# Four-layer graph network: the order of TensorE's matmuls within a pair of edge tiles in the third layer's pass

**Profile.** The page is one execution under the profiler, slowest core; times in us unless marked ns, Lnnn a source line. Parts: engine busy times, 40 slices in busy tenths (PEclk is TensorE's granted clock), DMA queues, the critical chain, the costliest instruction groups (busy, mean ns, idle before and its releaser), DMA issues. The chain is left out here.

```text
span 3805.1 us, 53960 instructions
## 1 busy us (share of the span) xinstructions
PE 2177.9 (57%) x13884; PEld 1776.7 (47%) x13884; DVE 2604.9 (68%) x6924; ACT 945.4 (25%) x2445; POOL 2224.7 (58%) x2151
## 2 busy tenths in 40 slices
PE   5720566650004611844357655555656699999987
PEld 4510566540004510534356554555655456666655
DVE  2973888999467954487756555644545678888885
ACT  2100000000000000100446442000001367777764
POOL 0877577778316745027477772777772456565661
PEclk7555555775557855565678777777677899999997
DMA  3000233210102311027244442533331688788871
GB/s 129 8 7 22 93 101 98 64 43 3 51 20 56 65 30 43 7 76 202 57 106 107 106 106 72 162 105 105 105 105 45 203 258 242 243 243 243 242 218 35
DMA packets 298159, 401.70 MB, mean 106 GB/s; under 512 B 121253, under 2 KB 218125, under 8 KB 296461
## 3 DMA queue, kind: packets, MB, share of 16 engines
q1 hardware_dynamic: 208152, 219.12, 18.9%
q0 software_dynamic: 87456, 170.60, 16.8%
q10 hardware_dynamic: 2373, 10.00, 0.7%
HBM read 369.49 MB, written 35.15 MB: 106 GB/s over the span
## 5 line engine op out<-in xcount | busy, mean ns | idle before, releaser
L1606 DVE TENSOR_TENSOR acc<-acc,ps 128x256 f32 x832 | 350.6, 421 | 428.9 <-PE ps L1650 422.2
L1868 POOL DMA_INDIRECT G<-XLD,src_t_sb x400 | 406.0, 1015 | 268.3 <-PE ps L2178 174.6
L765 POOL DMA_INDIRECT RECD<-REC,rank_c x416 | 457.8, 1100 | 149.7 <-issue 126.6
L1513 POOL DMA_INDIRECT a_G<-H2D,src_t_sb x416 | 402.9, 969 | 188.5 <-issue 126.4
L1650 PE MATMUL ps<-a_OH,a_G 128*128 128x128 f32 x1664 | 300.3, 364 | 208.9 <-DMA a_G<-H2D,src_t_sb 202.2
L1650 PEld LDWEIGHTS ps<-a_OH,a_G 128*128 128x128 f32 x1664 | 290.9, 276 | 218.3 <-issue 210.3
L1513 POOL DMA_INDIRECT ring<-WHD,dsts_t x320 | 303.2, 948 | 140.4 <-issue 94.7
L1650 PE MATMUL ps<-HT,ring 128*128 128x128 f32 x1408 | 251.1, 356 | 150.1 <-ACT ring L1550 147.2
L1650 PEld LDWEIGHTS ps<-HT,ring 128*128 128x128 f32 x1408 | 238.8, 265 | 162.5 <-issue 153.7
L2174 PE MATMUL ps<-HT,G 128*128 128x128 f32 x1664 | 285.8, 296 | 0.2 <-DVE acc L2087 0.2
L863 PE MATMUL ps<-win_d,X 128*128 128x25 f32 x832 | 187.6, 389 | 138.8 <-DVE X L815 138.8
(11 more groups left out here) (439 smaller groups left out, 5067.7 us busy)
## 6 DMA issues: line engine op xcount, KB each, us to landing
f_XR<-XRD SPq DMA_DIRECT2D x416, 192.0 KB
f_rowb<-LRD SPq DMA_DIRECT2D x104, 256.0 KB, 4.4
sc_lka_picked<-in_src_row_dram SPq DMA_DIRECT2D x26, 512.0 KB
X<-in_src_row_dram SPq DMA_DIRECT2D x26, 512.0 KB
HT<-DLOW SPq DMA_DIRECT2D x52, 256.0 KB
sc_lka_row<-SLOW SPq DMA_DIRECT2D x34, 256.0 KB, 3.3
lk_row<-SLOW SPq DMA_DIRECT2D x30, 256.0 KB
RECD<-REC,rank_c POOLq DMA_INDIRECT x416, 2.2
```

The source lines that it names most:

```text
L765: e.indirect_dma_start(out=g.RECD[:, :], out_offset=IOA(ap=g.rank_c[:, j:j + 1], axis=0), in_=REC[:, j, :], in_offset=None).then_inc(lande ...
L1513: e.indirect_dma_start(out=G[:, s, i, :], out_offset=None, in_=table, in_offset=IOA(ap=index[:, t:t + 1], axis=0))\
L1606: e.tensor_tensor(w, w, g.ps[i % BANKS][:, 0:D].rearrange("p (h n) -> p h n", h=2), ALU.add).then_inc(added, 1)
L1868: e.indirect_dma_start(out=G[:, t % RING, :], out_offset=None, in_=g.XLD[:, :], in_offset=IOA(ap=g.src_t[:, t:t + 1], axis=0))\
```

**Timings so far.**

| | before |
|---|---|
| median of 3 runs | 3810.84 us (3804.85 to 3812.26) |
| profiled execution, its own time | 3806.86 us |
| span of the profile | 3805.1 us |
| TensorE matmul busy | 2177.9 us (57%), 13884 instructions |
| VectorE busy | 2604.9 us (68%) |
| ScalarE busy | 945.4 us (25%) |
| GpSimd busy | 2224.7 us (58%) |

**Task.**

```python
h = jnp.maximum(_layernorm(x, axis=-1), 0.0)
x_l = (h @ W_l + b_l).reshape(n, H, C)          # H = 8 heads, C = 32
x_r = (h @ W_r + b_r).reshape(n, H, C)
x_j = x_l[src]
g = jax.nn.leaky_relu(x_r[dst] + x_j, NEG_SLOPE)
alpha = jnp.einsum('ehc,hc->eh', g, att) + jnp.log(edge_attr)[:, None]
amax = jax.ops.segment_max(alpha, dst, num_segments=n)
ex = jnp.exp(alpha - amax[dst])
denom = jax.ops.segment_sum(ex, dst, num_segments=n)
alpha = ex / (denom[dst] + 1e-16)
out = jax.ops.segment_sum(x_j * alpha[..., None], dst, num_segments=n)
x = x + out.reshape(n, H * C) + bias
```

**Patch.** In each pair TensorE now takes both halves of tile a and both halves of tile a + 1, and then the denominators of a and of a + 1. The wait for the chunk's weights (`split`) moves behind the four halves. The count `gathered` still rises after each denominator. Operands, shapes, banks and the number of instructions are unchanged.

```diff
                         if a >= 4:
                             e.wait_ge(added, a - 2)
                         for n in (a, a + 1):
-                            bank = SUM[n % 4]
                             for h in range(2):
-                                e.matmul(bank[:, h * P:(h + 1) * P], lhsT=G[:, n % RING, h * P:(h + 1) * P],
+                                e.matmul(SUM[n % 4][:, h * P:(h + 1) * P], lhsT=G[:, n % RING, h * P:(h + 1) * P],
                                          rhs=OH[:, n % HR, :], start=True, stop=True)
-                            if n % CH == 0:
-                                e.wait_ge(split, n // CH + 1)
-                            e.matmul(bank[0:24, 2 * P:3 * P], lhsT=WB[:, n // CH % 2, 2 * (n % CH) + 1::2 * CH],
+                        if a % CH == 0:
+                            e.wait_ge(split, a // CH + 1)
+                        for n in (a, a + 1):
+                            e.matmul(SUM[n % 4][0:24, 2 * P:3 * P],
+                                     lhsT=WB[:, n // CH % 2, 2 * (n % CH) + 1::2 * CH],
                                      rhs=OHB[:, n % HR, :], start=True, stop=True).then_inc(gathered, 1)
```

**After the run.** The edit hardly moved the run time (-0.35%).

| | before | after |
|---|---|---|
| median, measured together | 3808.68 us (3799.85 to 3812.91, 8 runs) | 3795.61 us (3791.43 to 3801.04, 8 runs) |
| ratio | | 0.9965, 95% interval 0.9955 to 0.9976 |
| span of the profile | 3805.1 us | 3789.7 us |

A forecast was written before the change was run, and what follows sets the result against it. The prediction took TensorE as the bound, save where it waits for VectorE's softmax chain. Saving 0.16 us per pair over 208 pairs gives 33 us, of which about half, 17 us, stays: 3794 us, between 3775 and 3812.

The forecast's parts named there:

- The bound: Third layer's edge pass: TensorE, busy 97% at full clock, sets the pace, save in rounds waiting for VectorE's softmax chain.
- The seams: Between halves and denominators on TensorE: a pair falls from 1.66 to 1.47 to 1.53 us, 0.16 saved, 33 over 208 pairs.
- What reaches the end: In rounds where TensorE waits for VectorE's scans it only waits longer; about half the pairs keep their gain, 17 us.
- The way to the other side: First denominator ends about 0.5 us later, delaying ScalarE's copy and VectorE's joins; 0.1 us per pair makes 3832 us; slower 0.10.

**Why the time was right and two of its terms were not.**

In what follows a round is TensorE's work on one pair of tiles, numbered 0 to 7 in each chunk of the softmax. Rounds 0, 1, 3 and 5 end with a transpose that waits for a step of VectorE's softmax chain; 2, 4, 6 and 7 are the quiet ones. The sums z are the additions of x_r in PSUM with which a round begins.

**The bound, half right.** The prediction said that TensorE sets the pace except where it waits for VectorE's chain. It does before the change: with the transposes moved behind the sums z, so that it hardly waits, the old order took 26.61 us per chunk of eight pairs, against 27.22. The prediction then let about half of the pairs keep their gain and took the others as unchanged (an earlier TensorE only waits longer there). Half did keep it: the four quiet rounds are shorter by 0.33 us each, 1.3 us in a chunk. The other four did not stay as they were. They are longer by 0.16 to 0.32 us each, 0.9 us in a chunk. This is the step that failed.

**The seams, right in kind and half in size.** The prediction found seams, extra time where TensorE goes from the f32 halves to a denominator of 24 columns and back, and sized the saving at 0.16 us per pair, 33 us in all. The trace after has 1.34 us for a pair against 1.66, 0.32 to 0.33 us, some 68 us in all. Two terms were too small. For the first, four loads in 0.53 us were divided by four, 0.13 us each. But the last load's own length (0.19 us) lies in the 0.53, and from start to start they are (0.53 - 0.19) / 3 = 0.11 us apart. The load of the denominator started 0.65 us after the first one, where an overlapped load would have started after 0.44. The seam cost 0.21 us, not 0.13. And two denominators in a row take 0.25 us to the next load, where two apart take 0.18 each: a further 0.11 us saved, where the sum had 0 to 0.06. With a denominator of 128 columns in the old order the seams vanished, a pair took 1.11 us, and the kernel 3777.57 us against 3812.41.

The Trainium skill, in "TensorEngine Tiling (Array Packing)", section "Key Properties", says that changing the tiling mode drains TensorE. Whether a 24-column matmul between full ones is such a change, no run here shows. The traces agree with it so far as that a load behind the seam starts 0.32 instead of 0.11 us after the last one, and not with a width of 128. But the transposes of one column in f32 (the scan's last column) follow full loads after 0.11 us. So not every narrow load pays, as these rows show (changed order, with the transposes moved behind the sums z):

```profile
3312.70 0.53 PEld L2141 LDWEIGHTS ps<-f_XR,f_OTB 128*128 128x128 bf16 x5 [0.33 <-issue]
3313.25 0.08 PEld L2153 LDWEIGHTS ps<-ident,f_AF 128*1 128x1 f32 x1
3313.36 0.08 PEld L2154 LDWEIGHTS ps<-ident,f_AF 128*1 128x1 f32 x1
3313.47 0.19 PEld L2173 LDWEIGHTS ps<-HT,G 128*128 128x128 f32 x1
```

The denominator of 128 columns also reads its weights with a step of 2 elements instead of 32, and width and step weren't tried apart, so which of them makes the seam is open.

**What reaches the end, wrong in size.** The prediction kept half of the saving. Measured, 13.1 us of some 68 arrived, a fifth. This is the main cause of the outcome: TensorE and VectorE take turns at setting the pace, because TensorE's transposes for the softmax chain stand ahead of the next sums in its program. In round 1, which holds a step of the chain, VectorE works without a gap once it has begun its first operation (changed kernel, timeline of VectorE, with the sums bent at line 1982 and the scan at line 2010):

```profile
3309.60 0.16 DVE L2081 TENSOR_TENSOR f_kept<-acc,f_AL 128x3 f32<-128x3 f32 x1 [0.59 <-DVE f_AF L2004]
3309.71 0.69 DVE L2094 TENSOR_TENSOR G<-G,f_WP 128x512 f32<-128x512 f32 x1
3310.32 0.15 DVE L2087 TENSOR_TENSOR acc<-f_kept,ps 128x3 f32 x1
3310.39 0.68 DVE L1990 TENSOR_REDUCE f_S<-f_R 128x16 f32<-128x512 f32 x1
3310.98 0.15 DVE L2081 TENSOR_TENSOR f_kept<-acc,f_AL 128x3 f32<-128x3 f32 x1
3311.05 0.68 DVE L1982 SCALAR_TENSOR_TENSOR f_R<-ps,f_att 128x512 f32<-128x512 f32 x1
3311.66 0.15 DVE L2087 TENSOR_TENSOR acc<-f_kept,ps 128x3 f32 x1
3311.72 0.28 DVE L2007 TENSOR_TENSOR f_V<-ps,f_R 128x128 f32<-128x128 f32 x1
3312.03 0.42 DVE L2010 TENSOR_TENSOR_SCAN f_AF<-f_R,f_V 128x128 f32<-128x128 f32 x1
```

and TensorE stands until the scan is done:

```profile
3312.51 0.08 PEld L2135 LDWEIGHTS ps<-ident,f_AF 128*1 128x1 f32 x1 [0.95 <-DVE f_AF L2010]
...
3312.62 0.30 PEld L2155 LDWEIGHTS ps<-G,ident 128*128 128x128 f32 x2
```

Only then does it start the next sums. It can't run ahead, so in the next round VectorE is the one that waits (0.42 us at 3314.51 in this trace), and in the quiet rounds too. A faster TensorE shortens the quiet rounds by the whole 0.33 us and then stands longer in front of the next transpose. The rounds 2 and 3 took 7.07 us before and after. Even with a denominator of 128 columns, which makes TensorE's pair 0.54 us shorter, they took 7.08. Over the pass a chunk of 27.22 us became 26.88, and TensorE's wait for the chain in one grew from 0.8 to 3.0 us (waits from 3100 to 3600 us).

The runs that settle it moved nothing but those transposes, behind the sums of their round. Then the old order took 3788.89 us and the new one 3735.38: the same change of order was worth 53.5 us. With VectorE's weighing cut to a quarter of its columns as well it was worth 64.8 us, 3786.83 to 3722.01, and the chunk fell from 26.61 to 24.02 us, 8 x 0.32. Cutting the weighing alone, with the transposes where they were, gave 3785.75 and 3775.64 us, a difference of 10.1, so the missing gain isn't a matter of VectorE's total load. The wait's place is. VectorE's work still counts inside the loop: the shorter weighing took 0.33 us from each of the rounds 1 and 3 of the new order (3.90 to 3.57 and 4.22 to 3.88 us).

**The way to the other side, real but small.** The forecast named the later end of the first denominator, and with it ScalarE's copy and VectorE's join. VectorE's join waits for that copy for 8.6 us in the pass now, and 0.7 us before. With both denominators ahead of the halves, so that the first tile is counted after its own halves and not after all four, the kernel took 3790.9 us against 3812.41, and round 0 lost 0.18 us: 4.7 us over the pass by the trace. The two intervals of the ratio (0.9942, 0.9926 to 0.9959, and 0.9965, 0.9955 to 0.9976) overlap slightly, so that the size stands on the trace alone.

**So** 3794 us was forecast and 3795.61 measured, by a saving taken at half its size (33 us for 68) and a loss taken far too small (16 us for 55). The two errors cancelled, so that the time came out right by luck.

**What stays open.** In the last 16 pairs, which have no sums, the changed kernel was 7.3 us faster in the profile, at a granted clock of 0.87 instead of 0.70. With a short weigh and the old order this stretch took 35.2 us at 1.00. Where both orders had the same clock there, 0.95 (transposes moved, short weigh), they took 35.9 and 35.3 us, which points to the clock for most of the 7.3 us. These are single executions, and the exact share stays open.

**What to carry to other kernels.**

A saving on the busiest engine is worth what its next wait leaves of it: list, for each round of the loop, which engine waited, before multiplying by the number of rounds. In a program in order, put a transpose that waits for another engine behind the work that doesn't need it; here this was worth 20.7 us in the old order and 60 us in the new one (the two runs of the new order were not taken side by side). Read the pace of loads from start to start, not as a merged row's length divided by its count.

**What the runs showed of the hardware.**

- At a granted clock of 1.00, a bf16 load of 24 columns starts 0.32 us after the f32 load ahead of it, and the next f32 load 0.18 us after it. Two such loads in a row take 0.25 us to the next f32 load. A bf16 load of 128 columns in the same place starts after 0.11 us, and the next load after another 0.11 us.
- The 24-column load takes 118 ns when it stands alone, the 128-column one 0.10 us. The Trainium skill, in "TensorE: Matmul & The Clock Gate", section "Weight-path perf modes — Fast Weight Load (FWL) and DoubleRow", says that the fast load is on only for 128 weights of a type that isn't FP32. That the narrower load is the longer one agrees with it.
- In the last 16 pairs the old order ran at a granted clock of 0.50, that is 1.2 GHz, from 3750 to 3770 us, with TensorE's matmuls busy throughout, after 1.00 from 3730 to 3745 us, with them busy 12.1 of those 15 us.
